# Decay matrices of a chunked scan: built from running sums by 32-row products and a ScalarE subtraction

## Chip, cores, metric

One core of one Trainium2 chip runs the whole program. The metric is the device time in microseconds. A profiled execution of the same program gives the trace. Engines: PE (TensorE), VectorE (DVE in rows), ScalarE (ACT), GpSimd (POOL), and the DMA queues.

## The reference, cut to what matters

A token mixer makes h (8 x 256 tokens, width 512) from x. An attention-like layer (a chunked state-space scan) and a mixture of 32 experts with a shared expert are added, each behind a layer norm. The change touches the scan only:

```
dt = softplus(params[..., 0]);  a = exp(-dt)
la = log(a) in chunks of 64;    cs = cumsum(la)
L  = where(tri, exp(cs_i - cs_j), 0)
scores = (C_i . B_j) * L;       y_diag = scores @ X
decay_states = exp(cs_last - cs_j);  states = sum_j decay_states_j B_j X_j
y_inter = (C_i @ S_prev) * exp(cs_i)
out = (y_diag + y_inter) * silu(res);  out @ w_out.T
```

The scan's sequences are 256 (token, head) pairs long: 16 tokens by 16 heads. A token tile of the kernel holds 16 tokens of each of the 8 batches, so 8 sequences. The kernel cuts each into two blocks of 128 positions instead of four of 64 (16 blocks a tile, NCK = 16), with a state carried from the first to the second. For each block it needs a 128x128 matrix exp(-(sum of dt from j+1 to i)) for j <= i, else 0.

## The kernel before

The work comes in three parts. A prologue computes powers of the mixer's poles. Then a loop over NT = 16 token tiles of 128 tokens (iterations 0 and 15 are written out, 1 to 14 run in a hardware loop on every engine). At its end each tile's tokens are scattered to the experts' lists in memory. Then come the experts and the final combine. The change lies in the loop.

Each engine runs its own instruction list, in order, and they meet by semaphores. There is no planner. The order in one iteration g:

- **PE** (`iteration`, lines 1187 to 1206): `projections` (dt, four bx blocks of 512, two C blocks, `tr_x2` of the tile before, two gate blocks w_r), `experts_in` of the tile before (router logits, shared up-projection), `decays`, `hgen` of the next tile, `scores` (turns of bx blocks and score products, in halves: turn 0, 1, score 0, 1, turn 2, 3, score 2, 3), `states`, `tr_h`, `ranks`, one product of `experts_out`, `outputs`, the rest of `experts_out`, `tr_x`, `project_out`.
- **ScalarE** (`main`, from line 500): copies of bx with softplus's Exp and Ln between the first and second, C copies (line 514), copy of x2T (519), the gate's sigmoids (526 to 528, three dependent activations for each half), the router's Exp and the shared expert's ReLU and Square (`tail_a`), and last the decays: dcy (533), e0 (536), rd (541). Then `front_h` (487), `copy_st` (557), `front_x` (493).
- **VectorE** (`iteration`, lines 872 to 888): `dt_in`, `v_gen` of the next tile, `dt_out` (748), `silu` (754), `route` of the tile before (805 to 843), `chunks` (762 to 779), the first layer norm of the next tile, `place`, `gate_y`, `shared`, `main_out` (791 and the second layer norm).
- **GpSimd** (`iteration`, lines 436 to 442): `front` of the next tile (388 to 404), `dt_tri` (415), `causal` (422, one select for each quarter of rd), `scatter` of the tile before (428).

The decays before the change. `dt_tri` on GpSimd writes rd[j, block, i] = dt[j] where j <= i, 2048 columns. PE's `decays` then makes, with full 128-row products, sigma (line 1084), the running sums for e0 (1091) and the sums between i and j for each quarter of rd (1099, four products of 512 columns into banks 4 and 5 in turn). ScalarE takes Exp(-x) of all, GpSimd zeroes the upper triangle, and VectorE multiplies by the scores (771).

Waits that the prediction follows:

```
turn_bx(k):  k < 2: g_ready 2g+1+k (VectorE's product of line 754); else xp_ready 4g+k-1 (VectorE, line 764)
score(k):    k < 2: e_ready; else p_ready 4g+k-1 (VectorE, line 771)
outputs:     st_ready, cts_ready (VectorE, line 779), p_ready
experts_in:  x2T_ready (ScalarE, line 519), dtin_ready
```

Of the kernel before, what the change touches and what calls it, by code (L numbers as in the profile page):

```python
# [21 lines left out]
ALU = mybir.AluOpType  # L22
# [48 lines left out]
def build(nc, t):  # L71
    ctx = ExitStack()
    with ctx:
# [54 lines left out]
        dr = sb("dr", [P, 4, NCK])  # L128
        dcy = sb("dcy", [P, NCK])
# [58 lines left out]
        sigma_done, decay_ready, rd_ready = (sem(n) for n in ("sigma_done", "decay_ready", "rd_ready"))  # L188
        e0_done, e0_ready, d_done, e_ready, em_ready = (sem(n) for n in ("e0_done", "e0_ready", "d_done", "e_ready", "em_ready"))
# [163 lines left out]
        def _(pool):  # L353
            step = Steps(pool, pool_step)
            for m in (ident, m_gt, m_le, m_lt, ones):
                pool.memset(m[:, :], 0.0 if m is ident else 1.0)
            pool.memset(diag[:, :], 1.0)
            pool.iota(number[:, :], pattern=[[1, 1]], base=0, channel_multiplier=1,
# [15 lines left out]
                                         base=0, pattern=[[-HEADS, J]], channel_multiplier=1))  # L374
            pool.affine_select(out=diag[:, :], in_=diag[:, :], compare_op=ALU.is_gt, fill=0.0,
# [35 lines left out]
            def dt_tri(g):  # L411
                pool.wait_ge(dt_ready, g + 1)
                if not (isinstance(g, int) and g == 0):
                    pool.wait_ge(y_done, 2 * g)
                pool.tensor_tensor(rd[:, :, :], m_le[:, :].unsqueeze(1).broadcast_to([P, NCK, P]),  # L415
                                   dr[:, 3, :].unsqueeze(2).broadcast_to([P, NCK, P]), ALU.mult).then_inc(rd_ready, 1)

# [18 lines left out]
            def iteration(g, first=False, last=False):  # L436
                if not last:
                    front(g + 1)
                dt_tri(g)
                causal(g)  # L440
                if not first:
                    scatter(g - 1)
# [33 lines left out]
        def _(act):  # L476
# [23 lines left out]
            def main(g, tail):  # L500
# [16 lines left out]
                if tail:  # L517
                    act.wait_ge(x2T_done, g)
                    act.activation(x2T[:, :, :], bank[3][:, :].rearrange("p (k t) -> p k t", k=KT), ACT.Copy).then_inc(x2T_ready, 1)
# [4 lines left out]

# [7 lines left out]
                act.wait_ge(sigma_done, g + 1)  # L532
                act.activation(dcy[:, :], bank[0][:, 0:NCK], ACT.Exp, scale=-1.0).then_inc(decay_ready, 1)
                act.wait_ge(e0_done, g + 1)
                for b in range(2):
                    last = act.activation(e0[:, 4 * b:4 * b + 4, :], bank[7][DS * b:DS * b + DS, :].rearrange("p (c i) -> p c i", c=4),
                                          ACT.Exp, scale=-1.0)
                last.then_inc(e0_ready, 1)
                for k in range(4):
                    act.wait_ge(d_done, 4 * g + k + 1)  # L540
                    act.activation(rd[:, 4 * k:4 * k + 4, :], bank[4 + k % 2][:, :].rearrange("p (c i) -> p c i", c=4),  # L541
                                   ACT.Exp, scale=-1.0).then_inc(e_ready, 1)
# [55 lines left out]
        def _(dve):  # L598
# [147 lines left out]
            def dt_out(g):  # L746
                dve.wait_ge(sp_ready, g + 1)
                stt(dr[:, 3, :], dr[:, 0, :], 0.0, dr[:, 2, :], ALU.max, ALU.add).then_inc(dt_ready, 1)  # L748
# [7 lines left out]
            def chunks(g):  # L756
# [21 lines left out]
                dve.wait_ge(e0_ready, g + 1)  # L778
# [220 lines left out]
        def _(pe):  # L999
# [31 lines left out]
            def projections(g, tail):  # L1031
# [9 lines left out]
                for k in range(4):  # L1041
# [5 lines left out]
                    project(bank[1 + k % 2], w_bx, 512 * k, 4, bx_done)  # L1047
                if first:
                    pe.wait_ge(loaded["w_c"], 16)
                for b in range(2):  # L1050
                    pe.wait_ge(bx_copied, 4 * g + 3 + b)
                    project(bank[1 + b], w_c, 512 * b, 4, c_done)
                if tail:
# [13 lines left out]
            def experts_in(g, dtin):  # L1067
                pe.wait_ge(x2T_ready, g + 1)
                if dtin is not None:
                    pe.wait_ge(dtin_ready, dtin)  # L1070
# [9 lines left out]
            def decays(g, tail):  # L1080
                pe.wait_ge(dt_ready, g + 1)
                if tail:
                    pe.wait_ge(lsum_ready, g)
# [236 lines left out]
```

## Time and profile before

| what | value |
|---|---|
| median of 3 runs | 1877.16 us (1862.58 to 1888.05) |
| profiled execution: span from first to last instruction | 1866.5 us |
| profiled execution's own time | not recorded beside its span; the span is 10.7 us below the median |
| busy, share of the span: PE, weight loads, VectorE, ScalarE, GpSimd | 85, 67, 44, 24, 27% |
| mean granted PE clock | 0.935 |
| time in the loop | from about 64 to 1198 us |

Busy time of PE counts pipelined matrix products, whose ends are modelled; "idle before" names the instruction that released the engine. An f32 product shows as two records. Line numbers are those of the kernel before.

### The profile page before, as it was taken

How to read it: one execution, taken by the hardware profiler on the slowest of the kernel's cores; microseconds unless marked ns; L12 is line 12 of the kernel's file. 1: busy time of each engine (PE TensorE's matmuls, PEld its weight loads, DVE VectorE, ACT ScalarE, POOL GpSimd, SP SyncE). 2: the span in 40 equal slices, each digit the busy share in tenths (PEclk: the TensorE clock that was granted, in tenths of full speed). 3: DMA queues.
4: the chain of work that ended last, by engine and by line, in shares of the span. 5: the costliest groups of instructions: out<-in, count | busy, mean ns of one | idle time of the engine just before them, and what ended most of it. 6: DMA issues, size and time to landing. Idle time of an engine off the chain costs nothing.

```text
span 1866.5 us, 36618 instructions
## 1 busy us (share of the span) xinstructions
PE 1582.0 (85%) x11922; PEld 1254.2 (67%) x11923; DVE 830.6 (44%) x2311; ACT 451.7 (24%) x1152; POOL 507.4 (27%) x545
## 2 busy tenths in 40 slices
PE   0699999999999999999999999879999999886000
PEld 0669778878778778778778788656666666664000
DVE  8544445545544544644644642322222222223675
ACT  0113123123123023033133133023333333332000
POOL 3331422423423413423423421110000000000775
PEclk9879999999989999999999999789999999998555
DMA  9200110110110110110100100335555566554886
GB/s 380 90 2 1 41 39 1 41 39 1 41 39 1 41 39 1 41 38 2 41 31 10 39 26 15 130 113 183 181 171 186 185 208 208 180 175 153 237 255 192
DMA packets 68731, 177.23 MB, mean 95 GB/s; under 512 B 10720, under 2 KB 12896, under 8 KB 63840
## 3 DMA queue, kind: packets, MB, share of 16 engines
q1 hardware_dynamic: 49312, 97.17, 15.1%
q0 software_dynamic: 19392, 79.71, 12.8%
q8 instruction: 16, 0.26, 0.1%
q14 instruction: 11, 0.09, 0.0%
HBM read 106.58 MB, written 70.25 MB: 95 GB/s over the span
## 4 chain that ended last, share of the span: by engine, by line
PE 56%; DVE 11%; DMA 9%; issue 8%; SPq 7%; POOL 4%; ACT 3%; DVEq 0%; POOLq 0%; ACTq 0%
PE bank L1027 18%; PE bank L1179 6%; DMA expert_results<-w_bx 5%; PE bank L1161 5%; PE bank L1163 4%; PE bank L1136 3%; PE bank L1118 3%; DMA w_bx<-expert_rows 3%; PE bank L1076 3%; PE bank L1259 2%; PE bank L1252 2%; DVE rs L722 2%; POOL w_bx L467 2%; PE bank L1013 2%; PE bank L1108 2%
## 5 line engine op out<-in xcount | busy, mean ns | idle before, releaser
L1027 PE MATMUL bank<-xT,w_bx 128*128 128x128 f32 x2048 | 235.3, 276 | 10.4 <-ACT bx L497 10.4
L1027 PEld LDWEIGHTS bank<-xT,w_bx 128*128 128x128 f32 x2048 | 231.8, 193 | 12.7 <-ACT bx L497 12.7
L946 DVE COPY w_bx<-bank 128x512 f32 x108 | 74.7, 692 | 335.5 <-PE bank L1259 295.8
L428 POOL DMA_INDIRECT expert_rows<-xn,slot_now x96 | 93.1, 969 | 280.7 <-DVE macc L859 256.3
L1252 PEld LDWEIGHTS bank<-xT,w_bx 128*128 128x128 f32 x928 | 113.0, 194 | 46.5 <-issue 45.4
L754 DVE TENSOR_TENSOR gt<-gt,bank 128x512 f32<-128x512 f32 x32 | 22.0, 688 | 267.5 <-ACT gt L528 267.5
L1252 PE MATMUL bank<-xT,w_bx 128*128 128x128 f32 x928 | 116.3, 279 | 13.7 <-issue 13.0
L422 POOL TENSOR_SCALAR_AFFINE_SELECT rd<-rd 128x512 f32<-128x512 f32 x64 | 41.6, 656 | 316.0 <-ACT rd L541 316.0
L591 ACT ACTIVATE us<-bank 128x128 f32<-128x128 f32 x216 | 60.0, 278 | 274.0 <-PE bank L1252 274.0
L1013 PE MATMUL bank<-ident,xn 128*128 128x128 f32 x564 | 87.8, 279 | 42.5 <-DVE xn L724 18.5
L1252 PEld LDWEIGHTS bank<-xT,w_o 128*128 128x128 f32 x800 | 96.5, 193 | 39.7 <-issue 39.7
L1027 PE MATMUL bank<-xT,w_c 128*128 128x128 f32 x1024 | 117.0, 275 | 0.0
L1027 PE MATMUL bank<-xT,w_r 128*128 128x128 f32 x1024 | 117.0, 275 | 0.0
L1027 PEld LDWEIGHTS bank<-xT,w_c 128*128 128x128 f32 x1024 | 115.6, 192 | 0.0
L1027 PEld LDWEIGHTS bank<-xT,w_r 128*128 128x128 f32 x1024 | 115.6, 192 | 0.0
L1179 PE MATMUL bank<-w_o,gt 128*128 128x512 f32 x256 | 114.9, 602 | 0.0
L1259 PE MATMUL bank<-w_bx,us 128*128 128x512 f32 x232 | 109.5, 594 | 0.0
L1252 PE MATMUL bank<-xT,w_o 128*128 128x128 f32 x800 | 99.5, 278 | 9.8 <-issue 9.8
L1161 PE MATMUL bank<-rd,xp 128*64 128x64 f32 x1024 | 105.3, 250 | 1.8 <-issue 1.8
L1013 PEld LDWEIGHTS bank<-ident,xn 128*128 128x128 f32 x564 | 67.5, 144 | 54.0 <-DVE xn L724 19.6
L404 POOL TENSOR_TENSOR wd<-tp 64x512 f32<-64x512 f32 x64 | 95.8, 1496 | 4.4
L415 POOL TENSOR_TENSOR rd<-m_le,dr 128x2048 f32<-128x2048 f32 x16 | 57.8, 3610 | 142.2 <-DVE dr L748 142.2
(253 smaller groups left out, 2557.2 us busy)
## 6 DMA issues: line engine op xcount, KB each, us to landing
w_bx<-expert_rows SPq DMA_DIRECT2D x112, 256.0 KB, 2.6
expert_results<-w_bx SPq DMA_DIRECT2D x108, 256.0 KB, 2.0
w_bx<-in_experts POOLq DMA_DIRECT2D x14, 1024.0 KB, 6.3
w_o<-in_experts POOLq DMA_DIRECT2D x14, 1024.0 KB, 6.0
expert_rows<-x2T SPq DMA_DIRECT2D x32, 256.0 KB, 3.1
w_bx<-in_w_bx SPq DMA_DIRECT2D x1, 4096.0 KB, 14.5
h_and_shared<-h SPq DMA_DIRECT2D x16, 256.0 KB, 2.1
w_c<-in_w_c SPq DMA_DIRECT2D x1, 2048.0 KB, 18.9
```

The costliest lines, as they stand in the source:

```text
L404: last = pool.tensor_tensor(wd[lanes, i, :, hh, :, :], V(0), V(1), op)
L415: pool.tensor_tensor(rd[:, :, :], m_le[:, :].unsqueeze(1).broadcast_to([P, NCK, P]), dr[:, 3, :].unsqueeze(2).broadcast_to([P, NCK, P]), A ...
L428: pool.indirect_dma_start(out=lists, out_offset=bass.IndirectOffsetOnAxis(ap=slot_now[:, k:k + 1], axis=0), in_=xn2[:, :], in_offset=None) ...
L591: act.activation(hu[:, m, :], bank[m][:, 0:P], ACT.Relu).then_inc(relu_step, 1)
L946: dve.tensor_copy(y_ring[:, slot_of(tile)], bank[3][:, :]).then_inc(y_ready, 1)
L1013: mm = pe.transpose(dst[:, P * k:P * k + P], src(k), ident[:, :])
L1027: mm = pe.matmul(dst[:, P * m:P * m + P], w[:, k, cols + P * m:cols + P * m + P], xT[:, k, :], start=(k == 0), stop=(k == KT - 1))
L1161: mm = pe.matmul(dst, xp[:, ck, :], rd_par[:, ck, par], start=True, stop=(ck % 2 == 0))
L1163: mm = pe.matmul(dst, st[:, ck // 2, :], ct_par[:, ck, par], start=False, stop=True)
L1179: mm = pe.matmul(bank[7][:, :], gt[:, k, :], w_o[:, k, :], start=(k == 0), stop=(k == 7))
L1252: mm = pe.matmul(bank[m][:, 0:P], w1[par][:, k, P * m:P * m + P], xsT[:, k, :], start=(k == 0), stop=(k == KT - 1))
L1259: mm = pe.matmul(bank[3][:, :], hu[:, m, :], w2[par][:, m, :], start=(m == 0), stop=(m == 1))
```

## The change

`dt_tri` and its semaphore go. VectorE's `dt_out` also writes dt into `dtx`, 4 groups of 32 columns with 4 used in each. After the bx projection PE's new `sums` makes three products: running sums turned, so that block 4r + c lies on partition 32r + c; sigma; and the running sums with positions on partitions. VectorE multiplies the first by a 0/1 mask into `blk` (128x512) and negates the third into `csj`. After the C projection PE's new `decays` spreads each group of 32 partitions with ones over all 128: four products with 32 rows and 512 columns, into banks 4, 5, 6 and 7. ScalarE, ahead of the gate's sigmoids now, takes ReLU(cs_i - cs_j) one block at a time with `csj` as bias, e0 from the first 64 partitions of the bank, and Exp(-x) of four blocks at a time.

```diff
@@ -126,6 +126,10 @@
+        dtx = sb("dtx", [P, 4, 32])
+        csj = sb("csj", [P, NCK])
+        block4 = sb("block4", [P, 4])
+        blk = sb("blk", [P, 4, P])
@@ -355,6 +359,8 @@
             pool.memset(diag[:, :], 1.0)
+            pool.memset(block4[:, :], 0.0)
+            pool.memset(dtx[:, :, :], 0.0)
             pool.iota(number[:, :], pattern=[[1, 1]], base=0, channel_multiplier=1,
@@ -372,6 +378,9 @@
                                          base=0, pattern=[[-HEADS, J]], channel_multiplier=1))
+            for r in range(4):
+                step.link(pool.affine_select(out=block4[:, :], in_=block4[:, :], compare_op=ALU.not_equal, fill=1.0,
+                                             base=-32 * r, pattern=[[-1, 4]], channel_multiplier=1))
             pool.affine_select(out=diag[:, :], in_=diag[:, :], compare_op=ALU.is_gt, fill=0.0,
@@ -408,13 +417,6 @@
-            def dt_tri(g):
-                pool.wait_ge(dt_ready, g + 1)
-                if not (isinstance(g, int) and g == 0):
-                    pool.wait_ge(y_done, 2 * g)
-                pool.tensor_tensor(rd[:, :, :], m_le[:, :].unsqueeze(1).broadcast_to([P, NCK, P]),
-                                   dr[:, 3, :].unsqueeze(2).broadcast_to([P, NCK, P]), ALU.mult).then_inc(rd_ready, 1)
             def causal(g):
@@ -436,7 +438,6 @@
                     front(g + 1)
-                dt_tri(g)
                 causal(g)
@@ -514,14 +515,28 @@
                     last.then_inc(c_copied, 1)
-                if tail:
-                    act.wait_ge(x2T_done, g)
-                    act.activation(x2T[:, :, :], bank[3][:, :].rearrange("p (k t) -> p k t", k=KT), ACT.Copy).then_inc(x2T_ready, 1)
+                act.wait_ge(csj_ready, g + 1)
+                act.activation(dcy[:, :], bank[0][:, P:P + NCK], ACT.Exp, scale=-1.0).then_inc(decay_ready, 1)
+                if not (isinstance(g, int) and g == 0):
+                    act.wait_ge(y_done, 2 * g)
+                for r in range(4):
+                    act.wait_ge(d_done, 4 * g + r + 1)
+                    for c in range(4):
+                        last = act.activation(rd[:, 4 * r + c, :], bank[4 + r][:, P * c:P * c + P], ACT.Relu,
+                                              bias=csj[:, 4 * r + c:4 * r + c + 1])
+                    last.then_inc(gap_ready, 1)
+                    act.activation(e0[:, 2 * r:2 * r + 2, :],
+                                   bank[4 + r][0:DS, :].rearrange("p (c hh i) -> p c hh i", c=2, hh=2)[:, :, 1, :],
+                                   ACT.Exp, scale=-1.0).then_inc(e0_ready, 1)
+                    act.wait_ge(gap_ready, 4 * g + r + 1)
+                    act.activation(rd[:, 4 * r:4 * r + 4, :], rd[:, 4 * r:4 * r + 4, :], ACT.Exp, scale=-1.0).then_inc(e_ready, 1)
+                    if r == 1 and tail:
+                        act.wait_ge(x2T_done, g)
+                        act.activation(x2T[:, :, :], bank[3][:, :].rearrange("p (k t) -> p k t", k=KT), ACT.Copy).then_inc(x2T_ready, 1)
                 ss = Steps(act, silu_step, 4)
...
                     act.wait_ge(res_done, 2 * g + b + 1)
                     part = gt[:, 4 * b:4 * b + 4, :]
@@ -529,17 +544,6 @@
                     tail_a(g - 1)
-                act.wait_ge(sigma_done, g + 1)
-                act.activation(dcy[:, :], bank[0][:, 0:NCK], ACT.Exp, scale=-1.0).then_inc(decay_ready, 1)
-                act.wait_ge(e0_done, g + 1)
-                for b in range(2):
-                    last = act.activation(e0[:, 4 * b:4 * b + 4, :], bank[7][DS * b:DS * b + DS, :].rearrange("p (c i) -> p c i", c=4),
-                                          ACT.Exp, scale=-1.0)
-                last.then_inc(e0_ready, 1)
-                for k in range(4):
-                    act.wait_ge(d_done, 4 * g + k + 1)
-                    act.activation(rd[:, 4 * k:4 * k + 4, :], bank[4 + k % 2][:, :].rearrange("p (c i) -> p c i", c=4),
-                                   ACT.Exp, scale=-1.0).then_inc(e_ready, 1)
@@ -745,7 +749,13 @@
                 dve.wait_ge(sp_ready, g + 1)
-                stt(dr[:, 3, :], dr[:, 0, :], 0.0, dr[:, 2, :], ALU.max, ALU.add).then_inc(dt_ready, 1)
+                stt(dr[:, 3, :], dr[:, 0, :], 0.0, dr[:, 2, :], ALU.max, ALU.add)
+                stt(dtx[:, :, 0:4], dr[:, 0, :].rearrange("p (r c) -> p r c", c=4), 0.0,
+                    dr[:, 2, :].rearrange("p (r c) -> p r c", c=4), ALU.max, ALU.add).then_inc(dt_ready, 1)
+                dve.wait_ge(cs_done, g + 1)
+                tt(blk[:, :, :], bank[0][:, 0:P].unsqueeze(1).broadcast_to([P, 4, P]),
+                   block4[:, :].unsqueeze(2).broadcast_to([P, 4, P]), ALU.mult).then_inc(blk_ready, 1)
+                ts_(csj[:, :], bank[0][:, P + NCK:P + 2 * NCK], -1.0, None, ALU.mult).then_inc(csj_ready, 1)
@@ -775,7 +785,7 @@
                         decayed(2 * half + k)
-                dve.wait_ge(e0_ready, g + 1)
+                dve.wait_ge(e0_ready, 4 * g + 4)
                 tt(ct_ck[:, :, 1, :], ct_ck[:, :, 1, :], e0[:, :, :], ALU.mult).then_inc(cts_ready, 1)
@@ -1045,11 +1055,13 @@
                     project(bank[1 + k % 2], w_bx, 512 * k, 4, bx_done)
+                sums(g)
                 if first:
...
                     project(bank[1 + b], w_c, 512 * b, 4, c_done)
+                decays(g)
                 if tail:
@@ -1067,7 +1079,7 @@
                 if dtin is not None:
-                    pe.wait_ge(dtin_ready, dtin)
+                    pe.wait_ge(decay_ready, dtin)
                 for k in range(KT):
@@ -1077,26 +1089,22 @@
-            def decays(g, tail):
+            def sums(g):
                 pe.wait_ge(dt_ready, g + 1)
-                if tail:
-                    pe.wait_ge(lsum_ready, g)
-                pe.matmul(bank[0][:, 0:NCK], m_gt[:, :], dr[:, 3, :], start=True, stop=True).then_inc(sigma_done, 1)
-                pe.wait_ge(rd_ready, g + 1)
+                pe.matmul(bank[0][:, 0:P], dtx[:, :, :].rearrange("p r c -> p (r c)"), m_le[:, :], start=True, stop=True)
+                pe.matmul(bank[0][:, P:P + NCK], m_gt[:, :], dr[:, 3, :], start=True, stop=True)
+                pe.matmul(bank[0][:, P + NCK:P + 2 * NCK], m_le[:, :], dr[:, 3, :], start=True, stop=True).then_inc(cs_done, 1)
+
+            def decays(g):
+                pe.wait_ge(blk_ready, g + 1)
                 later = not (isinstance(g, int) and g == 0)
                 if later:
+                    pe.wait_ge(p_ready, 4 * g)
                     pe.wait_ge(h2_step, g)
-                for b in range(2):
-                    mm = pe.matmul(bank[7][DS * b:DS * b + DS, :], ones[:, 0:DS], rd_half[:, 4 * b:4 * b + 4, 1, :],
-                                   start=True, stop=True)
-                mm.then_inc(e0_done, 1)
-                for k in range(4):
-                    if k >= 2:
-                        pe.wait_ge(e_ready, 4 * g + k - 1)
-                    elif later:
-                        pe.wait_ge(p_ready, 4 * g - 1 + k)
-                    pe.matmul(bank[4 + k % 2][:, :], m_gt[:, :], rd[:, 4 * k:4 * k + 4, :], start=True, stop=True).then_inc(d_done, 1)
+                pe.wait_ge(xnT_ready, g + 1)
+                for r in range(4):
+                    pe.matmul(bank[4 + r][:, :], ones[32 * r:32 * r + 32, :],
+                              blk[32 * r:32 * r + 32, :, :].rearrange("p c i -> p (c i)"), start=True, stop=True).then_inc(d_done, 1)
@@ -1110,7 +1118,7 @@
                     if k < 2:
-                        pe.wait_ge(e_ready, 4 * g + 3 + k)
+                        pe.wait_ge(e0_ready, 4 * g + 1 + k)
                     else:
@@ -1164,7 +1172,7 @@
             def ranks(g, now):
-                pe.wait_ge(e0_ready, now + 1)
+                pe.wait_ge(e0_ready, 4 * now + 4)
                 pe.wait_ge(mask_ready, g + 1)
@@ -1188,8 +1196,8 @@
                     experts_in(g - 1, g + 1)
-                decays(g, not first)
                 if not last:
+                    pe.wait_ge(e0_ready, 4 * g + 3)
                     hgen(g + 1)
```

## Rows read from the trace of the kernel before

**Rows 1.** Busy time by stretch (stretch, length, then PE, PEld, DVE, ACT, POOL, clock, DMA).

```profile
400.00:500.00 100.00, 99.08 (x798) 79.30 (x796) 52.17 (x152) 17.95 (x40) 41.60 (x45) 1.00 0.10 37
```

**Rows 2.** VectorE's timeline, line 791 in four iterations (start us, duration us).

```profile
418.33 0.69 DVE L791 TENSOR_TENSOR h<-h_cur,bank 128x512 f32<-128x512 f32 x1 [6.72 <-PE bank L1179]
...
488.78 0.69 DVE L791 TENSOR_TENSOR h<-h_cur,bank 128x512 f32<-128x512 f32 x1 [6.71 <-PE bank L1179]
...
563.61 0.69 DVE L791 TENSOR_TENSOR h<-h_cur,bank 128x512 f32<-128x512 f32 x1 [6.72 <-PE bank L1179]
...
632.94 0.69 DVE L791 TENSOR_TENSOR h<-h_cur,bank 128x512 f32<-128x512 f32 x1 [6.71 <-PE bank L1179]
```

**Rows 3.** PE in the timeline of one iteration, 426 to 502 us.

```profile
430.65 3.84 PE L1027 MATMUL bank<-xT,w_bx 128*128 128x128 f32 x32 [0.85 <-ACT bx L497]
...
434.33 7.31 PE L1027 MATMUL bank<-xT,w_c 128*128 128x128 f32 x64
...
453.53 0.29 PE L1084 MATMUL bank<-dr,m_gt 128*128 128x16 f32 x2
...
453.75 1.08 PE L1091 MATMUL bank<-rd,ones 128*64 128x512 f32 x4
...
454.76 4.04 PE L1099 MATMUL bank<-rd,m_gt 128*128 128x512 f32 x8
...
458.73 2.13 PE L1007 MATMUL bank<-wd,vz 128*64 128x64 f32 x64
...
461.81 2.05 PE L1118 MATMUL bank<-ct,bx 64*128 64x128 f32 x16
...
469.30 0.45 PE L1161 MATMUL bank<-rd,xp 128*64 128x64 f32 x6
```

**Rows 4.** VectorE in the timeline of the same iteration.

```profile
434.95 0.17 DVE L748 SCALAR_TENSOR_TENSOR dr<-dr 128x16 f32<-128x16 f32 x1
...
451.21 0.69 DVE L754 TENSOR_TENSOR gt<-gt,bank 128x512 f32<-128x512 f32 x1 [2.89 <-ACT gt L528]
...
451.82 0.18 DVE L805 TENSOR_TENSOR s_rt<-bank,brow 128x32 f32<-128x32 f32 x1
...
458.89 0.51 DVE L843 TENSOR_SCALAR gate<-posf,gsum 128x6 f32 x1
...
461.49 0.42 DVE L762 COPY xp<-bank 128x256 f32<-128x256 f32 x1 [2.09 <-PE bank L1108]
...
467.51 1.21 DVE L779 TENSOR_TENSOR ct<-ct,e 64x1024 f32<-64x1024 f32 x1
```

**Rows 5.** ScalarE in the timeline of the same iteration.

```profile
441.68 1.24 ACT L514 ACTIVATE ct<-bank 64x512 f32<-64x512 f32 x2 [2.33 <-PE bank L1027]
...
460.90 1.04 ACT L487 ACTIVATE xT<-bank 128x64 f32<-128x64 f32 x8 [1.47 <-PE bank L1007]
```

**Rows 6.** Groups of ScalarE's instructions by shape (busy us, mean ns, idle before).

```profile
L591 ACT ACTIVATE us<-bank 128x128 f32<-128x128 f32 x216 | 60.0, 278 | 274.0 <-PE bank L1252 274.0
...
L528 ACT ACTIVATE gt<-gt 128x512 f32<-128x512 f32 x32 | 20.2, 630 | 1.0
...
L557 ACT ACTIVATE st<-bank 64x256 f32<-64x256 f32 x32 | 12.2, 380 | 89.9 <-PE bank L1146 89.7
```

**Rows 7.** Waits of the whole kernel (us in total, times, longest us).

```profile
POOL tp L388 <- DVEq L680: 21.8, 1, 21.8
```

**Rows 8.** Stretches of 2 us, columns as rows 1.

```profile
110.00:112.00 2.00, 0.63 (x6) 0.39 (x4) 2.00 (x2) 0.76 (x2) 1.81 (x2) 1.00 0.00 0
...
112.00:114.00 2.00, 1.56 (x11) 1.24 (x12) 1.90 (x5) 0.00 (x0) 2.00 (x2) 0.52 0.00 0
...
132.00:134.00 2.00, 2.00 (x5) 0.89 (x4) 0.00 (x0) 0.00 (x0) 0.00 (x0) 0.86 0.03 8
...
544.00:546.00 2.00, 2.00 (x22) 1.51 (x21) 1.63 (x7) 0.00 (x0) 0.00 (x0) 0.90 0.00 0
...
554.00:556.00 2.00, 2.00 (x3) 0.57 (x2) 0.00 (x0) 0.00 (x0) 0.23 (x1) 0.54 0.31 117
```

More of the change, by code:

```diff
@@ L187, in build @@
         res_done, sigmoid_ready, silu_step, g_ready = (sem(n) for n in ("res_done", "sigmoid_ready", "silu_step", "g_ready"))
-        sigma_done, decay_ready, rd_ready = (sem(n) for n in ("sigma_done", "decay_ready", "rd_ready"))
-        e0_done, e0_ready, d_done, e_ready, em_ready = (sem(n) for n in ("e0_done", "e0_ready", "d_done", "e_ready", "em_ready"))
+        cs_done, decay_ready, csj_ready, blk_ready = (sem(n) for n in ("cs_done", "decay_ready", "csj_ready", "blk_ready"))
+        e0_ready, d_done, gap_ready, e_ready, em_ready = (sem(n) for n in ("e0_ready", "d_done", "gap_ready", "e_ready", "em_ready"))
         bxtr_done, xp_ready, scores_done, p_ready, cts_ready = (sem(n) for n in ("bxtr_done", "xp_ready", "scores_done", "p_ready", "cts_ready"))
```

## Prediction, made before the change was run

> **What bounds the kernel now.** I read the busy shares by stretch first. Between 400 and 500 us TensorE (PE) is busy 99 of 100 us, VectorE 52, ScalarE 18, GpSimd 42 [rows 1]. So the middle of the kernel, sixteen iterations of one token tile each, looks bound by PE. The repeating landmark is the addition after the output projection (line 791): it starts at 418.33 and again at 488.78, a period of 70.45 us; the other loop iterations repeat it, except the one that ends at 563.61 [rows 2]. Next the order of work inside that period on PE [rows 3]: the bx projection with one wait of 0.85 us, the C projection from 434.33, the gate projection and the router and shared-expert products up to 453.53, the decays up to 458.73, hgen, turns and scores, and the outputs from 469.30. Last, how much slack the other engines have, since PE's share of busy time does not say who is next in line. VectorE waits 2.09 us for the first turned block when it starts `chunks` at 461.49 [rows 4]. That is the number to keep in mind: after `route`, which ends at 458.89 + 0.51 = 459.40, VectorE is only 2.1 us ahead of PE.
>
> **What leaves PE.** The decays stretch runs from 453.53 to 458.73 [rows 3]: 5.20 us an iteration: sigma 0.22, e0 1.01, four full-height products of 512 columns 3.97.
>
> **What comes to PE.** (a) Three small sums. Sigma, two records, held PE from 453.53 to 453.75, so 3 x 0.22 = 0.66 us. (b) Four 32-row products of 512 columns, each in its own bank. No row shows products on different row groups. Upper end: one after another like line 1099, 3.97 us. Lower end: line 1091 laid two products beside each other on column halves and PE was free after 1.01 us (453.75 to 454.76), where two of line 1099 take 1.98; four beside each other could not be under that, so 1.0. I take 1.1, by that nearer row. (c) A new wait. `sums` stands behind the bx projection, which ends at 434.33, but VectorE's dt_out (line 748) runs from 434.95 to 435.12, behind v_gen [rows 3, 4]. With the second copy of dt (0.1 more) and the hand-over PE starts near 435.35: 1.0 us, and the C projection is queued behind it. Sum for PE alone: -5.20 + 0.66 + 1.1 + 1.0 = -2.44 us.
>
> The Trainium skill, TensorE: Matmul & The Clock Gate, section on packing small matmuls, gives four 32-row tiles a measured speedup of 3.07. My estimate from it is 3.97 / 3.07 = 1.3 us instead of 1.1, so -2.2 instead of -2.4. No row of before can show it.
>
> **Where PE then stands.** Sums end at 436.0, C projection (7.2) at 443.2, spreads at 444.3; what lay between 441.5 and 453.53 before (four transposes, gate projection, router, shared up-projection, 12.0) at 456.4, hgen and the first turns (458.73 to 461.81, 3.1) and scores (2.0) at 461.5. The third turn there needs xp_ready from VectorE's `chunks`.
>
> **The chain on ScalarE.** Before, ScalarE did the decays after the gate's sigmoids. Now they come before them, and are more work. The second C copy (441.68, 1.24 us [rows 5]) moves with PE to 443.35 and ends at 444.6; dcy, 16 columns, adds some 0.1. Then four blocks, each of four ReLUs of 128x128 from a bank, one Exp of 64x256 and one Exp of 128x512. Rows for these: 278, 380 and 630 ns each [rows 6]. Upper end, nothing overlaps and 0.03 between dependent ones: 4 x 0.278 + 0.38 + 0.63 + 0.06 = 2.2 us. Lower end: the eight copies of line 487 are 251 ns each but take 1.04 us together [rows 5, 6], so each hides 0.14 us of the one before; with that for all six a block is 1.3 us. The ReLU's bias is a column of per-partition values, which no ScalarE row has. I take overlap among the ReLUs only (0.20 apart): 0.80 + 0.38 + 0.63 + 0.04 = 1.85 us. Four blocks and the x2T copy (0.6): 8.0 us, to 452.7. The sigmoids of one half are three dependent activations of 512 columns, 630 ns for line 528 [rows 6], 1.95 us with the hand-overs; two halves end at 456.6. The product and the step to the router sum are 0.6 (451.21 to 451.82 [rows 4]): 457.2, where it was 451.82. So `route` starts 5.4 us later, and VectorE had 2.1 to give.
>
> The Trainium skill, ScalarE: Activation LUTs, section What ACT_TABLE_LOAD costs, says that an activation's [128,1] pointer operand adds about 93 ns and that neighbours overlap by about 93. By its figures my estimate of a block is 2.0 us, and the iteration 0.6 us longer than in the sum here. No row of before has such an operand.
>
> **The wait that takes over.** `route` takes 451.82 to 459.40 = 7.6 us [rows 4]; without GpSimd's selects beside its last part I take 7.3: 464.5. The first copy and product of `chunks` (0.6) give xp_ready at 465.15. PE has waited since 461.5: 3.7 us, in the middle of the scores. `chunks` took 461.49 to 467.51 + 1.21 = 468.72, with 1.1 us of waiting for scores in it; without, 6.1: 470.6. PE's states, transposes and a shared-expert product fit beside that, and the outputs start near 470.9, 1.6 later than the 469.30 of before. All after that is unchanged, but VectorE's `place` comes later too, and with it GpSimd's scatters and its front for the next tile, which run beside the second layernorm; the one iteration in which that front was early against the layernorm was 1.1 us shorter (69.33 to 70.45 [rows 2]), so I take another 0.4 for one that is 0.4 later. Period: +2.0 us instead of -2.4. Fifteen iterations have a route in front of chunks (the first has none): +30 us. What the change hides at no cost: GpSimd's triangle (line 415) leaves an engine with slack; the two vector operations behind cs_done fill VectorE's idle time ahead of the sigmoid product; the prologue's extra memset and selects lie under the 21.8 us in which GpSimd waits for the powers [rows 7]. No DMA is moved.
>
> **The clock.** In the first iteration PE was busy for only 0.63 of the 2 us from 110 and 1.56 of the next 2, 1.8 us idle in a row, and the granted clock fell from 1.00 to 0.50, 1.2 GHz, at 112 and came back only in 132 to 134, within the output projection: 20 us [rows 8]. Inside a later iteration it fell at 545.6 without a long wait and rose at 555.8 (0.90 and 0.54 of the two slices): 10.2 us. What that cost: the period to 563.61 was 74.83, 4.4 more, and the next, to 632.94, was 69.33, 1.1 less, since GpSimd's front was done earlier [rows 2]. So 0.43 us per us at the low clock. The 0.85 us wait in the bx projection never brought it down. A wait of 3.7 us just ahead of the outputs, longer than those 1.8, should bring it down most times, and as in the first iteration the outputs, small products, do not bring it back: some 21 us x 0.43 = 9 us, less about 2 given back (the bx wait and the new sums wait vanish when dt comes early enough): 7 us. I count 12 of 15 iterations: +85 us.
>
> **Sum.** The trace holds one execution with a span of 1866.5 us, 10.7 below the median of the three runs, 1877.16; I add the difference to the median: 1877 + 30 + 85 = 1992 us.
>
> **Rivals.**
> 1. *The wait comes but the clock holds, or PE fills the wait itself.* If the spreads run one after another (3.97), PE arrives 2.9 us later, at 464.4, waits under 1 us, and the clock has no cause to fall. Period still +2.0: 1877 + 30 = 1907. For it: no row shows overlap over row groups, and the clock stayed at 1.00 in nearly every iteration of before. Against: line 1091 does overlap.
> 2. *PE stays the bound: faster.* The ScalarE block or `route` is so much shorter that xp_ready meets PE at 461.5; then the period is PE's own, -2.44 x 15 = -37: 1840. `chunks` must start by 460.9 instead of 464.5, which is where it decides: blocks of 0.95 us with my `route`. At the lower end of 1.3 us chunks starts at 462.3 and the period is 70.3, no change. So it needs an error of mine somewhere in the chain as well. For it: PE's 99%. Against: a chain of 12.6 us from the C copy to the router sum that can be read off line by line.
> 3. *Worse.* Blocks of 2.2 us and the clock down in all 15 iterations: period +2.0 + 4 x 0.35 = +3.4, each fall 7.5: 1877 + 15 x 10.9 = 2041.
>
> **How the numbers follow.** Chances: forecast 0.50, rival 1 0.25, rival 2 0.12, rival 3 0.13. Two per cent, about what a measurement of this kernel can tell from no change, is 37.5 us: 1839.6 to 1914.7. Slower: the forecast and rival 3, less a little for a clock that falls seldom: 0.60. Same: rival 1 and part of rival 2: 0.29. Faster: the rest, 0.11. The range reaches from under rival 1, with part of rival 2, to rival 3: 1860 to 2045. The likeliest case's own range is 1940 to 2030 (8 to 15 falls).
>
> **What would show it.** Right: PE idle of 3 to 4 us ahead of the third turn (line 1108), released by VectorE's xp copy; VectorE's gate product waiting for ScalarE until after the router products; the sixteen ReLUs and eight Exps spanning some 7.4 us; a wait of about 1 us ahead of the sums; a granted clock of 0.50 through the outputs of most iterations. Wrong: the spreads taking near 4 us; a clock of 1.00 in the loop; a period under 70 us, which would mean that `chunks` was not late.

## The result and the profile after

The changed kernel takes 1973.61 us (median of 4 runs, 1965.28 to 1979.88) against 1869.87 for the kernel before (4 runs, the three shown and one taken beside it). The ratio is 1.058, 95% interval 1.053 to 1.063: 6% slower. The forecast was 1992 in a range of 1860 to 2045, slower. The profiled execution spans 1963.5 us. A run that took over 1.5% longer than the fastest of its kernel is left out of every ratio in this document; there is one of e12_weave_copy and three of e5_late7.

Line 791 is line 801 now. VectorE's timeline of the kernel after, at this line in four iterations (answers to [rows 2]):

```profile
285.73 0.69 DVE L801 TENSOR_TENSOR h<-h_cur,bank 128x512 f32<-128x512 f32 x1 [6.71 <-PE bank L1187]
...
360.50 0.69 DVE L801 TENSOR_TENSOR h<-h_cur,bank 128x512 f32<-128x512 f32 x1 [6.72 <-PE bank L1187]
...
440.73 0.69 DVE L801 TENSOR_TENSOR h<-h_cur,bank 128x512 f32<-128x512 f32 x1 [6.71 <-PE bank L1187]
...
517.04 0.69 DVE L801 TENSOR_TENSOR h<-h_cur,bank 128x512 f32<-128x512 f32 x1 [6.71 <-PE bank L1187]
```

The periods are 74.8, 80.2 and 76.3 us where before there were 70.45. Neighbours differ by up to 8 us over the loop, although the work in each is the same. From the first of the sixteen (131.87) to the last (1290.25) the mean is 77.2; before, from 137.36 to 1197.95, it was 70.7. So the loop lost 98 us, the whole of the 97 us between the two profiled executions; what stands behind the loop takes 673 us against 669.

PE in the timeline of the iteration from 440 us, to be held against [rows 3]:

```profile
455.62 0.39 PE L1094 MATMUL bank<-m_le,dtx 128*128 128x128 f32 x2
...
456.20 7.39 PE L1037 MATMUL bank<-xT,w_c 128*128 128x128 f32 x64
463.52 1.14 PE L1106 MATMUL bank<-blk,ones 32*128 32x512 f32 x8
464.60 0.66 PE L1023 MATMUL bank<-ident,xn 128*128 128x128 f32 x4
...
476.80 2.13 PE L1017 MATMUL bank<-wd,vz 128*64 128x64 f32 x64
478.86 1.09 PE L1116 MATMUL bank<-ident,bx 128*128 128x128 f32 x8
479.88 2.05 PE L1126 MATMUL bank<-ct,bx 64*128 64x128 f32 x16
484.75 1.97 PE L1116 MATMUL bank<-ident,bx 128*128 128x128 f32 x8 [2.82 <-DVE bd L774]
486.65 3.78 PE L1126 MATMUL bank<-ct,bx 64*128 64x128 f32 x16
```

The spreads took PE from 463.52 to 464.60, 1.08 us for what had been 3.97: they lie beside each other. Then read the second pair of turns and scores (from 484.75) beside the first pair (from 478.86): the same eight transposes take 1.09 us at 478.86 and 1.97 at 484.75, the same sixteen scores 2.05 and 3.78. Ahead of the second pair stands a wait of 2.82 us, released by VectorE's `chunks`. It is there in each of the fourteen iterations of the hardware loop, 2.81 or 2.82 us each time, and 4.40 us long in the last iteration. VectorE and ScalarE in the timeline of the same iteration say why (answers to [rows 4, 5]):

```profile
464.96 1.14 ACT L525 ACTIVATE rd<-bank,csj 128x128 f32<-128x128 f32 x4
465.97 0.38 ACT L528 ACTIVATE e<-bank 64x256 f32<-64x256 f32 x1
466.23 0.63 ACT L532 ACTIVATE rd<-rd 128x512 f32<-128x512 f32 x1
466.75 1.13 ACT L525 ACTIVATE rd<-bank,csj 128x128 f32<-128x128 f32 x4
...
472.58 0.65 ACT L541 ACTIVATE gt<-bank 128x512 f32<-128x512 f32 x1
```

```profile
474.58 0.69 DVE L764 TENSOR_TENSOR gt<-gt,bank 128x512 f32<-128x512 f32 x1 [17.41 <-ACT gt L543]
476.39 0.69 DVE L764 TENSOR_TENSOR gt<-gt,bank 128x512 f32<-128x512 f32 x1 [1.13 <-ACT gt L543]
477.00 0.18 DVE L815 TENSOR_TENSOR s_rt<-bank,brow 128x32 f32<-128x32 f32 x1
...
484.07 0.42 DVE L772 COPY xp<-bank 128x256 f32<-128x256 f32 x1
```

A ScalarE block is 1.79 us (464.96 to 466.75). VectorE idles 17.4 us for the sigmoids, then does the gate products, `route` (477.00 to 484.07) and only then the copy for which PE waits. The granted clock around it, stretches of 2 us, columns as [rows 8]:

```profile
482.00:484.00 2.00, 0.00 (x0) 0.00 (x0) 1.68 (x8) 0.00 (x0) 0.00 (x0) 1.00 0.00 0
484.00:486.00 2.00, 1.25 (x6) 1.25 (x7) 2.00 (x7) 0.00 (x0) 0.00 (x0) 0.54 0.00 0
...
492.00:494.00 2.00, 2.00 (x8) 1.51 (x7) 1.67 (x3) 0.30 (x1) 0.00 (x0) 0.50 0.00 0
494.00:496.00 2.00, 2.00 (x17) 0.99 (x17) 1.56 (x9) 0.00 (x0) 0.00 (x0) 0.90 0.00 0
```

It fell at 484.2, still in the wait, and came back at 494.4; in this iteration it fell once more in the outputs, from 501.2 to 508.0. Read in stretches of 1 us, the loop from 70 us to its last line 801 has 297 us at 1.2 GHz (a granted clock of 0.50); before it was 44. The clock fell in the first iteration, as before, and then at the wait in every one of the fifteen others: ten of these falls last 10.2 us and five 27 to 31 us. In three iterations it falls a second time.

### The profile page after: what moved, and what is told of

It is laid out like the page before. It is cut to its first block, busy times and chain, and to the rows that moved or that the text cites. A ratio compares the mean times of both kernels' runs of the same rounds, so it can differ in the third digit from the quotient of the medians.

```text
span 1963.5 us, 36921 instructions
## 1 busy us (share of the span) xinstructions
PE 1641.6 (84%) x11922; PEld 1321.4 (67%) x11923; DVE 794.9 (40%) x2359; ACT 508.2 (26%) x1440; POOL 451.2 (23%) x535
## 4 chain that ended last, share of the span: by engine, by line
PE 50%; DVE 13%; ACT 10%; issue 8%; DMA 7%; SPq 6%; POOL 4%; DVEq 0%; POOLq 0%; ACTq 0%
PE bank L1037 14%; PE bank L1187 6%; PE bank L1169 5%; PE bank L1144 4%; PE bank L1171 4%; PE bank L1260 4%; PE bank L1267 4%; DMA w_bx<-expert_rows 3%; ACT rd L525 3%; PE bank L1126 3%; DMA expert_results<-w_bx 3%; PE bank L1023 2%; POOL w_bx L468 2%; ACT rd L532 2%; PE bank L1116 2%
## 5 line engine op out<-in xcount | busy, mean ns | idle before, releaser
L1169 PE MATMUL bank<-rd,xp 128*64 128x64 f32 x1024 | 121.6, 280 | 0.9 <-ACT st L561 0.9
L1023 PEld LDWEIGHTS bank<-ident,xn 128*128 128x128 f32 x564 | 67.4, 146 | 66.9 <-DVE xn L947 20.5
L1169 PEld LDWEIGHTS bank<-rd,xp 128*64 128x64 f32 x1024 | 80.5, 168 | 43.0 <-issue 20.3
L498 ACT ACTIVATE bx<-bank 128x512 f32<-128x512 f32 x64 | 38.1, 596 | 262.7 <-PE bank L1037 262.7
```

Of the source, the lines that this page charges most:

```text
L1023: mm = pe.transpose(dst[:, P * k:P * k + P], src(k), ident[:, :])
L1169: mm = pe.matmul(dst, xp[:, ck, :], rd_par[:, ck, par], start=True, stop=(ck % 2 == 0))
```

## The experiments

All times are medians; each ratio is to runs of the kernel before that were taken beside them on the same chip (medians of 1874.28, 1873.74 and 1865.67 us). Three of the kernels leave a part of the computation out, as their expectations say. One number sums up the clock: its mean over the stretch from 200 to 1200 us, the column before the last two.

### The wait filled: e1_fill

```diff
                     else:
+                        if k == 2 and not (isinstance(g, int) and g == 0):
+                            pe.wait_ge(lsum_ready, g)
+                            for _ in range(12):
+                                pe.matmul(bank[0][:, 384:512], ident[:, :], m_gt[:, :], start=True, stop=True)
                         pe.wait_ge(xp_ready, 4 * g + k - 1)
```

> The changed kernel with 12 idle-time products of 128x128 put on PE ahead of the third turn (2.7 us of work into an unused corner of a bank, first iteration excepted). Theory (late vector engine makes a wait, the wait lowers the clock, and the low clock is most of the price): the third turn starts as late as before, PE is busy in the wait, the clock falls in 3 iterations at most, the bx wait of 0.85 us and the sums wait of 1.0 us come back; time 1900 us, 1885 to 1920. Rival (the lost time is the late chain and the wait itself, the clock only goes with it): within 1% of the changed kernel, 1955 to 1990.

Measured: 1892.95 us, ratio to before 1.009 (1.004 to 1.014). PE does 12 x 15 = 180 products more than it needs, and the kernel is 81 us faster than the changed one. The long stretch, of the changed kernel and then of this one:

```profile
200.00:1200.00 1000.00, 959.56 (x7566) 800.14 (x7565) 431.20 (x1469) 263.85 (x728) 260.49 (x310) 0.89 0.06 24
```

```profile
200.00:1200.00 1000.00, 986.32 (x8369) 830.41 (x8369) 475.40 (x1545) 281.34 (x776) 270.85 (x322) 0.97 0.07 26
```

The clock goes from 0.89 to 0.97 (before: 0.99). More iterations fit into the same 1000 us. The two waits that vanish when dt comes early are back: bx holds PE 0.9 us in 7 iterations, and dtx holds the weight load of the first sum up to 1.0 us and its product 0.8 us, in 9 and 8 of them. Mean period 71.7: with the clock nearly held the change costs 1.0 us an iteration, 14 us in all. The other 84 of the 98 us that the loop had lost went with the clock (in the medians of the two kernels it is 81). It still fell in 8 stretches of the loop, not in 3 at most, and 85 us of it are at 1.2 GHz, against 44 before, so a part of the 14 us is clock too.

### More work for PE: e2_full

```diff
-                    pe.matmul(bank[4 + r][:, :], ones[32 * r:32 * r + 32, :],
-                              blk[32 * r:32 * r + 32, :, :].rearrange("p c i -> p (c i)"), start=True, stop=True).then_inc(d_done, 1)
+                    pe.matmul(bank[4 + r][:, :], ones[:, :],
+                              blk[:, :, :].rearrange("p c i -> p (c i)"), start=True, stop=True).then_inc(d_done, 1)
```

> The changed kernel with its four spread products taken over all 128 rows, so that they can't lie beside each other (it leaves out the selection of the 32 rows: each block gets the sum of four blocks' running sums). PE has 2.9 us more work in each iteration. Theory: PE uses up the wait, third turn waits under 0.3 us, clock holds in all but 3 iterations, 1900 us (1880 to 1920), so faster than the changed kernel. Rival (PE is the bound in the changed kernel): 16 x 2.9 = 46 us slower than it, 2020.

Measured: 1918.87 us, ratio 1.024 (1.019 to 1.029). Four full-height products an iteration, 2.9 us more work, and 55 us less time than the changed kernel. PE's wait ahead of the third turn is 0.83 us in fourteen of fifteen iterations and 2.47 in the last, and the clock's mean is 0.98. The quiet period, of an iteration without a fall, is 71.5. The wait was expected under 0.3.

The median sits at the edge of what was expected, and not because of the loop: that takes 1081 us, 78 less than in the changed kernel. What stands behind it takes 697 us instead of 673, since other values send the tokens to other experts. The loads of the experts' lists, in the changed kernel and in this one:

```profile
w_bx<-expert_rows SPq DMA_DIRECT2D x112, 256.0 KB, 2.7
```

```profile
w_bx<-expert_rows SPq DMA_DIRECT2D x118, 256.0 KB, 2.6
```

The rival, 2020, is out: PE is not the bound of the changed kernel.

### The late chain alone, without the change: e5_late7

```diff
+            late_step = sem("late_step")
+
+            def late(g):
+                ls = Steps(dve, late_step, 7)
+                ls.start(g)
+                for _ in range(7):
+                    ls.link(tt(tv[:, 512:1024], z64[:, 0, 0:64, :].rearrange("p g b -> p (g b)"),
+                               z64[:, 1, 0:64, :].rearrange("p g b -> p (g b)"), ALU.max))
+                ls.end()
...
                     route(g - 1)
+                    late(g - 1)
```

> The kernel before, nothing of the change in it, with 7 extra vector operations of 128x512 (some 0.7 us each with their waits, 5 us) between route and chunks, against a slack of 2.1 us. Theory: PE waits some 2.9 us ahead of the third turn in 15 iterations and the granted clock falls in most of them; 1870 + 15 x (2.9 + 4 to 6) = 1985 (1950 to 2010). Rival (the clock falls for the narrow 32-row products or the new order of PE, not for the wait): clock as before, 1870 + 15 x 2.9 = 1914 (1900 to 1925).

Measured: four runs from 1946.81 to 2010.26 us, too far apart for an interval, beside 1874.28. The trace is of the fastest, 1946.81, and only that one is compared here. PE's waits from 200 to 1200 us (in total, times, longest), and the long stretch:

```profile
PE bank L1119 <- DVE bd L764: 21.0, 13, 1.6
```

```profile
200.00:1200.00 1000.00, 976.14 (x7574) 791.13 (x7573) 503.69 (x1521) 219.52 (x494) 314.88 (x325) 0.92 0.07 25
```

The kernel before, made late on VectorE and in nothing else, is 4% slower in its fastest run, with a clock of 0.92. That is the picture of the change without its products, its order or its ScalarE work. The wait is 1.6 us, not the 2.9 I expected, and 3.1 in the last iteration. Over the loop, which lost 88 us, these waits are 26 us; 205 us of the loop are at 1.2 GHz against 44, and the clock fell in thirteen of the fifteen iterations with a wait. The clock price for so short a wait was higher than I had put it.

### A shorter ScalarE block: e3_one, e4_imm

```diff
-                    for c in range(4):
-                        last = act.activation(rd[:, 4 * r + c, :], bank[4 + r][:, P * c:P * c + P], ACT.Relu,
-                                              bias=csj[:, 4 * r + c:4 * r + c + 1])
+                    last = act.activation(rd[:, 4 * r:4 * r + 4, :], bank[4 + r][:, :].rearrange("p (c i) -> p c i", c=4), ACT.Relu,
+                                          bias=csj[:, 4 * r:4 * r + 1])
```

> The changed kernel with one ReLU of 512 columns instead of four of 128 (it leaves out the per-block subtrahend: one bias column serves four blocks). Theory: a ScalarE block takes 1.3 us instead of 1.79, the chain is 2.0 us shorter, PE's wait falls from 2.8 to about 0.9 us, and the clock holds in most iterations: 1880 us (1865 to 1900). Rival (any wait ahead of the outputs brings the clock down): clock falls as often as in the changed kernel, 1945 (1930 to 1960).

Measured: 1916.52 us, ratio 1.021 (1.016 to 1.026), between the two expectations. The block is 1.36 us. PE's wait is 1.07 us in every iteration but the last, where it is 2.71. But the clock still falls: its mean is 0.92. Quiet iterations take 69.5 us, less than the 70.45 of before; most of those with a fall take 77 to 81. Both expectations missed here: after a wait of 1.07 us the clock fell in seven of fourteen iterations, and in the last too. (Wrong values cost this kernel little behind the loop: 684 us for 673.)

e4_imm is the changed kernel with `bias=...` struck out of the four ReLUs.

> The changed kernel with its ReLUs without a bias (it leaves out the subtraction of the running sum of j). Theory (a bias taken from a column costs ScalarE about 0.1 us an instruction): mean of the ReLUs falls from 387 to about 290 ns, their spacing from 0.25 to 0.16 us, a block from 1.79 to 1.4 us. Rival (it costs nothing, 387 ns is the bank's access): mean stays at 387.

ScalarE's group of ReLUs by shape, in the changed kernel and in this one:

```profile
L525 ACT ACTIVATE rd<-bank,csj 128x128 f32<-128x128 f32 x256 | 73.2, 387 | 0.0
```

```profile
L525 ACT ACTIVATE rd<-bank 128x128 f32<-128x128 f32 x256 | 50.9, 313 | 0.0
```

387 ns with a bias column, 313 without, and a block of 1.41 us instead of 1.79: the column costs 0.09 us an instruction in their spacing ((1.79 - 1.41) / 4). The 93 ns for a pointer operand that the Trainium skill gives (ScalarE: Activation LUTs, section What ACT_TABLE_LOAD costs) agree with that spacing; the mean durations differ by 74 ns. The one run took 1987.38 us. What stands behind the loop takes 31 us more of it than in the changed kernel, since other values send the tokens to other experts. Its loop takes 1155 us, as long as the changed kernel's 1158, although PE's wait is 1.35 us instead of 2.82: the clock is at 0.85, and fell in fourteen of the fifteen iterations with a wait.

### The placement on ScalarE undone: e10_after

The edit moves the loop of four blocks behind the sigmoids' `ss.end()`, and the x2T copy ahead of the sigmoids.

> The changed kernel with the placement on ScalarE undone: dcy and x2T first, then the gate's sigmoids, then the four blocks, PE's order as in the change. Theory: the sigmoids end near 454 in the iteration of the prediction, so route and chunks are on time, but hgen needs the third block out of its bank: blocks from 454.0, third bank free at 459.0, hgen 2.5 us late, and the block that frees it also frees turns; a wait of 2 to 3 us ahead of hgen, and the clock falls in many iterations: 1930 (1890 to 1980). Rival (the placement ahead of the sigmoids is all that is wrong): no wait, 1845.

Measured: 2081.4 us (two runs), ratio 1.112 (1.105 to 1.120), far above the 1980 that was the most expected. PE in its timeline:

```profile
922.63 3.08 PE L1017 MATMUL bank<-wd,vz 128*64 128x64 f32 x64 [2.60 <-ACT e L540]
...
932.14 1.97 PE L1116 MATMUL bank<-ident,bx 128*128 128x128 f32 x8 [2.86 <-DVE bd L774]
```

The wait ahead of hgen is the one expected. The second was not: the router's Exp stands behind the blocks on ScalarE too, VectorE waits 6.5 us for it inside `route`, and PE waits 2.86 us for `chunks` as in the changed kernel. Two waits an iteration, a period of 85.3 in most, and a clock of 0.84. So the placement ahead of the sigmoids was the better of the two; what was wrong is that `route` hung behind either.

### The router moved forward: e7_router

```diff
 VectorE
-                silu(g)
                 if not first:
                     route(g - 1)
+                silu(g)
                 chunks(g)
 ScalarE, in the loop over the blocks
                     if r == 1 and tail:
+                        router_exp(g - 1)
+                    if r == 0 and tail:
                         act.wait_ge(x2T_done, g)
 PE
                     project(bank[1 + b], w_r, 512 * b, 4, res_done)
+                    if b == 0 and tail:
+                        router(g - 1, g + 1)
```

`router` is the first half of `experts_in`, `router_exp` the first half of `tail_a`.

> The changed kernel with the router moved forward: x2T is copied after the first ScalarE block, PE makes the router's logits between the two halves of the gate projection, ScalarE takes the router's Exp after the second block, and VectorE does route before the gate product, in the time in which it waited 17 us for the sigmoids. Theory (route behind the sigmoids was what made chunks late): no wait ahead of the third turn, quiet period 68.0 us (PE's own, with the sums wait of 1.0 us back), clock falls in 2 to 5 iterations; 1845 us (1830 to 1860), faster than before. Rival (the clock falls in the outputs anyway since the rest of PE is shorter): period 68 but falls in 8 or more, 1890.

Measured: 1837.56 us, ratio to before 0.980 (0.974 to 0.985). PE and VectorE in its timeline:

```profile
573.01 3.74 PE L1042 MATMUL bank<-xT,w_r 128*128 128x128 f32 x32
576.59 0.98 PE L1091 MATMUL bank<-w_rt,x2T 128*128 128x32 f32 x8
...
586.78 1.09 PE L1125 MATMUL bank<-ident,bx 128*128 128x128 f32 x8
587.81 2.05 PE L1135 MATMUL bank<-ct,bx 64*128 64x128 f32 x16
589.79 1.09 PE L1125 MATMUL bank<-ident,bx 128*128 128x128 f32 x8
```

```profile
577.60 0.19 DVE L820 TENSOR_TENSOR s_rt<-bank,brow 128x32 f32<-128x32 f32 x1 [12.51 <-PE bank L1091]
```

`route` now begins at 577.60, in the time that VectorE had idled, and the second pair of turns follows the scores without a wait. Twelve of its fifteen periods lie between 66.9 and 68.3, most at 68.25; PE alone was put at 70.45 - 2.44 = 68.0. The clock fell in three of these fifteen iterations. The price of the change was the order of one routine that the change does not touch.

### The same without the change: e13_before_router

The same move of the router in the kernel before.

> The kernel before with the router's logits, Exp and route moved forward and nothing else of this case. Theory (route was hidden in the kernel before, PE is its bound): periods 70.4, within 0.5% of before. Rival (the gain of e7_router comes from the router's place and not from the cheaper decays): 2% faster than before.

Measured: 1874.25 us, ratio 1.004 (1.001 to 1.007). In the kernel before `route` was hidden, so the 2% of e7_router belong to the cheaper decays, once the move uncovers them.

### Two more waits of PE: e8_sums, e9_copy, e11_weave, e12_weave_copy

e8_sums places `sums(g)` between the halves of the C projection. e9_copy also copies the second bx block before ScalarE's wait for dt. e11 and e12 are e8 and e9 with the shared expert's products 1 and 2 between the two halves of `outputs`.

```diff
 e8_sums, in projections
-                sums(g)
...
                     project(bank[1 + b], w_c, 512 * b, 4, c_done)
+                    if b == 0:
+                        sums(g)
 e9_copy, in main
                 copy_bx(g, 0)
+                copy_bx(g, 1)
...
-                for k in range(1, 4):
+                for k in range(2, 4):
 e11_weave, in outputs
                     mm.then_inc(y_done, 1)
+                    if b == 0 and tail:
+                        experts_out_part(g - 1, 1, 3)
```

> As e7_router, and the three small sums stand between the two halves of the C projection instead of ahead of it. Theory: the sums wait of 1.0 us goes, blk is still early for the spreads; 15 us less than e7_router, 1830 (1815 to 1845). Rival (the wait only moves to the copy of the second half or to the spreads): same as e7_router.

> As e8_sums, with the earlier copy of the second bx block, without the woven products. Theory: quiet period 65.3 us; the falls of the clock stay, half of the iterations or some other share: 1828 us (1805 to 1845). Rival (the falls pace themselves so that their mean price rises with every us saved): no gain, 1837.

> As e8_sums, and two of the three shared-expert products of 512 columns that stood behind the outputs now stand between the outputs' two halves; no work is added or taken. e8_sums had quiet periods of 66.1 us and in every second iteration a fall of the clock of 6.8 us at the end of the outputs, which made that period 70.4. Theory (the fall belongs to the long run of small products in the outputs): no fall in the loop, all periods near 66.2, 1837 - 7 x 4.3 = 1807 us (1795 to 1820). Rival (the fall comes whatever stands in the outputs, once the period is that short): as e8_sums, 1837.

> As e11_weave, and ScalarE copies the second bx block before it waits for VectorE's dt. Theory: PE's wait of 0.85 us in the bx projection goes, period 65.3, 12 us less than e11_weave: 1795 (1780 to 1810). Rival (dt then comes late for the sums and the wait moves there): as e11_weave.

| kernel | median us | ratio to before (95%) | clock, 200 to 1200 us |
|---|---|---|---|
| e7_router | 1837.56 | 0.980 (0.974 to 0.985) | 0.98 |
| e8_sums | 1837.09 | 0.980 (0.974 to 0.986) | 0.96 |
| e9_copy | 1831.45 | 0.980 (0.973 to 0.987) | 0.95 |
| e11_weave | 1839.0 | 0.985 (0.978 to 0.991) | 0.97 |
| e12_weave_copy | 1818.15 | 0.971 (0.965 to 0.978) | 0.97 |

e8_sums gained nothing though its wait is gone. VectorE's line 806 in its timeline:

```profile
479.86 0.69 DVE L806 TENSOR_TENSOR h<-h_cur,bank 128x512 f32<-128x512 f32 x1 [6.74 <-PE bank L1197]
...
545.97 0.69 DVE L806 TENSOR_TENSOR h<-h_cur,bank 128x512 f32<-128x512 f32 x1 [6.71 <-PE bank L1197]
...
616.35 0.69 DVE L806 TENSOR_TENSOR h<-h_cur,bank 128x512 f32<-128x512 f32 x1 [6.78 <-PE bank L1197]
...
682.47 0.69 DVE L806 TENSOR_TENSOR h<-h_cur,bank 128x512 f32<-128x512 f32 x1 [6.71 <-PE bank L1197]
```

66.1 and 70.4 in turn. The 66.1 is two us shorter than e7's 68.25, but 0.9 of that is the bx wait, which is missing in each iteration behind a fall. In every second iteration a fall of 6.8 us at the end of the outputs takes the gain back. Neither of its expectations had that.

In e9 PE has no wait left in the loop from 104 to 1137 us, as expected. Its quiet period is again 66.1, not 65.3, and the clock falls in seven of its fifteen iterations. Its median lies in the range of the theory and 6 us from the rival's number, which the runs' spread does not tell apart.

The woven products were to end these falls and did so only in part. In e11's trace the loop has one fall of 17 us and a few of 3.4 to 6.8 besides that of the first iteration, and its median is e8's. Its rival stands no worse than its theory. By the traces, one execution each, the loop's time at 1.2 GHz goes from 85 us (e8) to 65 (e11), and from 113 (e9) to 61 (e12).

e12 is the best version, 3% faster than before and 8% faster than the changed kernel; it missed its 1795 and the range around it too. Its interval overlaps those of e9 and e7, so which of the last two edits earned it is not settled.

## Why the prediction was right, and where it was off

- **What leaves and comes on PE.** Right: 5.20 us out, spreads 1.08 (1.1 forecast), sums 0.58 (455.62 to 456.20; 0.66 forecast). The second estimate of the spreads, 1.3 us, was too long here. e7 shows PE's own period, 68.25 (68.0).
- **The sums wait of 1.0 us.** It exists in quiet iterations (the product waits 0.8 us, its weight load 1.0, in e1 and e7), and vanishes behind a fall of the clock, as the clock part had it.
- **The ScalarE block.** 1.79 us for 1.85, but for another reason. I let ReLUs of 278 ns overlap to 0.20; they are 387 ns and overlap to 0.25. The two Exps, which I let overlap with nothing, do overlap: 465.97 to 466.75 is 0.78 us where I had 1.05. Two errors, of 0.2 and 0.3 us and of opposite sign, so the good agreement is luck. The second estimate, 2.0 us, was further off.
- **The wait that takes over.** Right in place and releaser, mis-sized: 2.82 us for 3.7, below the 3 to 4 that were to show it. `route` took 7.07 for 7.3, the blocks with the x2T copy 7.6 for 8.0, sigmoids and products 4.4 for 4.5, and PE came 0.2 later than forecast.
- **The chain's share.** The term of +2.0 us an iteration, 30 us, was too large: e1 puts it at 1.0 in the mean, 14 us, and the quiet periods of e1 (71.3) and e2 (71.5) at 0.8 and 1.1. The wait that was 0.9 us too long is most of the error. The rest may be the 0.4 for GpSimd's later front, which no run tests by itself.
- **The clock's share.** 85 us forecast, 84 measured between the loops of the changed kernel and e1. The form was off: I had 12 falls of 21 us each that last into the output projection. The trace has a fall in all fifteen iterations with a wait, and 19 low stretches in the loop in all. Ten of the fifteen last only 10.2 us; the one shown ended at 494.4, before the outputs, and the sign of 0.50 all through the outputs did not hold there. The total, 253 us more than before at the low clock, is by luck my 12 x 21 = 252. The price was 84 us for the 212 us at the low clock that e1 took away, 0.40 us per us for my 0.43. And e3, e4 and e5 show that I had the clock fall too seldom: behind waits of 1.1 to 1.6 us it fell in half or more of the iterations.
- **The rivals.** Rival 1 could be made by hand: e2 is its spreads one after another. Its loop takes 20 us more than before where the rival had 30; that its 1919 is near 1907 is luck, since 24 us of it come from behind the loop. Rival 2 (PE the bound, 1840) is what e7 builds, 1838. Rival 3's full count of falls, fifteen of fifteen, did occur; its blocks of 2.2 us, its period and its 7.5 us for each fall did not.

Left open: what decides in which iteration the clock falls. Behind waits of 0.83 us (e2) it fell in three of fourteen, of 1.07 (e3) in seven of fourteen, of 1.35 (e4) and 1.6 (e5) in all but one or two, of 2.8 (the changed kernel) in all; in the kernel before, with none at the turns, in two of fifteen. But with no wait of PE at all (e9) it fell in seven of fifteen.

## What to carry to other kernels

When one engine is 99% busy, look for the engine that is second: here VectorE arrived 2.1 us before PE needed it. New work upstream on ScalarE let `route` begin 21.4 us behind the bx projection instead of 17.5, and that turned a saving of 2.2 us an iteration on PE (e7) into a loss. Before moving work ahead of a handover, list what else hangs behind that handover in program order (here a routine that did not need it), and move that into the idle time which the handover leaves. And where small products follow a wait on PE, price the wait with the clock: 2.8 us of waiting cost 1.0 us of period and 5.6 us of clock an iteration.

## What the runs showed of the hardware that was not expected

- Adding work to PE made the program faster: twelve products into the wait, 1974 to 1893 us; 2.9 us more of spreads, 1974 to 1919.
- Removing a wait need not help: e8's shorter periods are 66.1 us where e7 has 68.25, and its time did not move, since the clock then fell in every second iteration for 6.8 us. In e9 PE had no wait from 104 to 1137 us, and the clock fell in seven of fifteen iterations.
- A shorter wait need not help either: 1.35 us (e4) instead of 2.82, and a loop of 1155 us instead of 1158.
- Four 32-row products of 512 columns in four banks took 1.08 us where four of 128 rows took 3.97.
- A per-partition bias column lengthens a 128x128 ReLU from 313 to 387 ns (e4).
